# Wide attention on one core: scores and query/key projections from rounded halves instead of fp32

**Profiler page.** How to read it: one execution, slowest core, us unless ns; L and a number is a source line. 1 busy time by engine, 2 the same in 40 slices (tenths; PEclk the granted TensorE clock), 3 DMA queues, 4 the chain that set the end, 5 groups by cost and what they waited for, 6 DMA issues and landing times.

```text
span 1762.3 us, 29997 instructions
## 1 busy us (share of the span) xinstructions
PE 1375.6 (78%) x9690; PEld 1017.9 (58%) x9690; DVE 837.2 (48%) x2160; ACT 701.7 (40%) x1711; POOL 363.7 (21%) x389
## 2 busy tenths in 40 slices
PE   1559749999779999999999769659999469995880
PEld 0449726666456666666666559525666236664770
DVE  5452146664445555555455442235554335545542
ACT  0114305555246766666666314214444224452110
POOL 1335343330100000000000035322220100001646
PEclk9869969999889999999999769869999779996895
DMA  3325533430200000000010035432321033320462
GB/s 117 90 64 165 136 103 96 114 105 28 87 1 4 4 0 3 3 0 3 3 53 11 24 97 158 105 87 81 90 80 41 22 89 90 85 69 25 137 140 70
DMA packets 107528, 118.14 MB, mean 67 GB/s; under 512 B 17444, under 2 KB 85048, under 8 KB 106792
## 3 DMA queue, kind: packets, MB, share of 16 engines
q1 hardware_dynamic: 81176, 92.51, 17.6%
q0 software_dynamic: 7488, 15.35, 4.0%
q10 hardware_dynamic: 18768, 9.05, 1.7%
HBM read 84.08 MB, written 33.46 MB: 67 GB/s over the span
## 4 chain that ended last, share of the span: by engine, by line
PE 47%; DVE 15%; issue 14%; ACT 14%; DMA 4%; POOL 3%; SPq 2%; DVEq 1%; ACTq 0%; POOLq 0%
ACT shared L2357 7%; PE scores L701 6%; PE probs_ps L713 5%; ACT attn_work L2380 4%; PE probs_ps L1517 3%; PE probs_ps L1520 3%; PE mixed L1533 3%; PE scores L1497 3%; PE scores L1499 3%; DVE shared L2303 2%; PE scores L2190 2%; PE misc L2230 2%; DVE attn_neg_max L1730 2%; DVE wide_neg_max L2292 2%; PE misc L2176 1%
## 5 line engine op out<-in xcount | busy, mean ns | idle before, releaser
L1730 DVE TENSOR_REDUCE attn_neg_max<-scores 128x4 f32<-128x1024 f32 (+1 forms) x192 | 214.8, 1131 | 200.2 <-PE scores L1499 136.4
L1855 ACT ACTIVATE shared<-probs_ps 128x512 f32<-128x512 f32 (+1 forms) x384 | 196.0, 562 | 148.2 <-PE probs_ps L1520 145.6
L2357 ACT ACTIVATE shared<-scores,wide_neg_max 128x384 f32<-128x384 f32 x256 | 151.8, 593 | 162.1 <-DVE wide_neg_max L2292 115.8
L1520 PE MATMUL probs_ps<-attn_q,attn_k_own 128*128 128x256 f32 (+1 forms) x768 | 194.6, 364 | 0.0
L231 POOL TENSOR_SCALAR ln_var<-ln_mv 128x2 f32<-128x2 f32 (+2 forms) x41 | 9.4, 230 | 792.3 <-DVE ln_mv L223 770.2
L1100 POOL DMA_INDIRECT w_up<-moe_table_x,table_lists x138 | 132.6, 961 | 146.2 <-issue 70.6
L2292 DVE TENSOR_REDUCE wide_neg_max<-scores 128x1 f32<-128x384 f32 x256 | 130.6, 551 | 51.0 <-PE scores L2193 50.2
L1520 PEld LDWEIGHTS probs_ps<-attn_q,attn_k_own 128*128 128x128 f32 x768 | 145.4, 197 | 12.1
L701 PE MATMUL scores<-xnt_stage,w_up 128*128 128x256 f32 x552 | 136.1, 391 | 3.3 <-DVE xnt_stage L916 2.1
L1499 PE MATMUL scores<-attn_k_own,attn_q 128*128 128x512 f32 x256 | 136.6, 601 | 0.0
L1497 PE MATMUL scores<-attn_mask,ident_bf 128*128 128x512 bf16 x256 | 103.2, 403 | 38.6 <-DMA attn_k_own<-attn_rows_k 36.4
(11 more groups left out here) (274 smaller groups left out, 2337.6 us busy)
## 6 DMA issues: line engine op xcount, KB each, us to landing
w_up<-in_l_up SPq DMA_DIRECT2D x69, 256.0 KB, 2.5
attn_q<-attn_rows_q SPq DMA_DIRECT2D x48, 256.0 KB
attn_rows_k<-attn_work SPq DMA_DIRECT2D x96, 96.0 KB, 1.9
attn_rows_q<-attn_work SPq DMA_DIRECT2D x96, 96.0 KB, 1.9
attn_k_own<-attn_rows_k SPq DMA_DIRECT2D x192, 48.0 KB
moe_table_y<-w_up ACTq DMA_DIRECT2D x69, 128.0 KB
w_down<-in_l_down SPq DMA_DIRECT2D x2, 2048.0 KB, 7.9
attn_work<-in_l_mask SPq DMA_DIRECT2D x8, 512.0 KB, 4.2
```

The lines of the kernel that those rows point to most:

```text
L1520: ins = nc.tensor.matmul(heads[:, i, seen], self.m.k_own[:, s, g, 2 * pair + i, kt * P:(kt + 1) * P], self.m.q[:, s, g, seen], start=False ...
L1730: nc.vector.tensor_reduce(self.m.neg_max[:, qt, :, g], scores, AX.X, ALU.max, negate=True).then_inc(self.scores_drained.sem, 1)
L1855: nc.scalar.activation(out, scores, ACT.Exp, scale=float(1 / np.sqrt(HD))).then_inc(self.probs_drained.sem, 1)
L2357: nc.scalar.activation(self.probs[:, p % 2, n, :], k.scores[:, n, 0:S + MEM], ACT.Exp, bias=self.neg_max[:, p % 2, n:n + 1], accum_out=sel ...
```

**Starting point.**

| what | value |
|---|---|
| time, median of 3 runs | 1769.58 us (1767.07 to 1776.2) |
| profiled execution, own time | 1764.15 us |
| its span in the profile | 1762.3 us |
| TensorE (PE) busy | 1375.6 us, 78% |
| VectorE (DVE) busy | 837.2 us, 48% |
| ScalarE (ACT) busy | 701.7 us, 40% |
| wide attention, maxima L2292 | 256 x 551 ns |
| wide attention, exponentials L2357 | 256 x 593 ns |
| window 700 to 800 us: PE / DVE / ACT busy | 92.21 / 55.40 / 66.94 us |
| granted TensorE clock in that window | 1.00 |

**Computes.**

```python
# cut: layer L2 of the reference
x = x + tanh(g_xattn[2]) * attention(layernorm(x), ctx, ctx)
#   q = queries @ wq + bq            (128 -> 16 heads x 64)
#   k = concat(keys @ wk + bk, mk)   (256 keys of the context, 128 memory keys)
#   v = concat(values @ wv + bv, mv)
#   p = softmax(q k^T / sqrt(64))
#   out = (p v) @ wo + bo
```

**Modification.** Queries, keys, projection weights (of queries and keys), memory keys, normalised x and context are each kept as a high part rounded to the type `float32r` and a low part that holds the rest. Each of the products becomes three: high x high, high x low, low x high. ScalarE writes the high parts; VectorE subtracts them from the source and writes the low parts. For queries and keys this is a new step of VectorE in each unit (`v_qk`), and it is now that step that signals `misc` as drained. Once per batch the context and x are split too. The halves lie in buffers of the narrow attention, whose key buffer GpSimd therefore clears again before the next narrow attention (`clear_own`). The factor 1/8 on the queries moves into the weights. The transposition of the next batch's x moves from pair 5 to pair 6.

```diff
@@ clear_own, called first by GpSimd in the next narrow attention
+    def clear_own(self, pool, order):
+        nc = self.core.nc
+        order.mark(nc.gpsimd.memset(self.k_own[:].bitcast(F32), 0.0))
+        order.wait()
+        for i in range(GH):
+            ins = nc.gpsimd.memset(self.k_own[i * Q32:i * Q32 + 1, :, :, i, :].bitcast(F32), 1.0)
...
@@ class WideAttention, TensorE
+    def t_terms(self, out, first, second):
+        nc = self.k.nc
+        nc.tensor.matmul(out, first[0], second[0], start=True, stop=False)
+        nc.tensor.matmul(out, first[0], second[1], start=False, stop=False)
+        return nc.tensor.matmul(out, first[1], second[0], start=False, stop=True)
...
         pe.wait_ge(*self.misc_drained(n))
         if p == 0:
-            pe.wait_ge(*self.ctx_loaded(16 * (b + 1)))
-        nc.tensor.matmul(k.misc[:, 0:S], self.wq[:, p, :], self.xnt(b), start=True, stop=True)
-        nc.tensor.matmul(k.misc[:, S:2 * S], self.wk[:, p, :], self.ctx_t, start=True, stop=True)\
-            .then_inc(self.misc_full.sem, 1)
+            pe.wait_ge(*self.ctx_lo(b + 1))
+        self.t_terms(k.misc[:, 0:S], [self.w_halves[:, 0, h, p, :] for h in range(2)],
+                     [self.x_halves[:, h, :] for h in range(2)])
+        self.t_terms(k.misc[:, S:2 * S], [self.w_halves[:, 1, h, p, :] for h in range(2)],
+                     [self.ctx_halves[:, h, :] for h in range(2)]).then_inc(self.misc_full.sem, 1)
...
-        for j, r in enumerate(heads):
-            nc.tensor.matmul(k.scores[:, 2 * qt + j, 0:S], self.q[r, p % 2, qt * P:(qt + 1) * P],
-                             self.key[r, p % 2, :], start=True, stop=True)
-        for j, r in enumerate(heads):
-            nc.tensor.matmul(k.scores[:, 2 * qt + j, S:S + MEM], self.q[r, p % 2, qt * P:(qt + 1) * P],
-                             self.mem_k[r, p, :], start=True, stop=True).then_inc(self.scores_full.sem, 1)
+        terms = ((0, 0), (0, 1), (1, 0))
+        for n, (a, c) in enumerate(terms):
+            for j, r in enumerate(heads):
+                nc.tensor.matmul(k.scores[:, 2 * qt + j, 0:S], self.q[r, p % 2, a, qt * P:(qt + 1) * P],
+                                 self.key[r, p % 2, c, :], start=(n == 0), stop=(n == 2))
+        for n, (a, c) in enumerate(terms):
+            for j, r in enumerate(heads):
+                ins = nc.tensor.matmul(k.scores[:, 2 * qt + j, S:S + MEM], self.q[r, p % 2, a, qt * P:(qt + 1) * P],
+                                       self.mem_halves[r, c, p, :], start=(n == 0), stop=(n == 2))
+                if n == 2:
+                    ins.then_inc(self.scores_full.sem, 1)
...
@@ class WideAttention, VectorE
+    def v_qk(self, dve, b, p):
+        k, nc = self.k, self.k.nc
+        dve.wait_ge(*self.qk_hi(self.PAIRS * b + p + 1))
+        for out, ps, bias in ((self.q, k.misc[:, 0:S], self.bias[:, 2, p:p + 1]),
+                              (self.key, k.misc[:, S:2 * S], self.bias[:, 1, p:p + 1])):
+            ins = nc.vector.scalar_tensor_tensor(out=out[:, p % 2, 1, :], in0=ps, scalar=bias,
+                                                 in1=out[:, p % 2, 0, :].bitcast(F32), op0=ALU.add, op1=ALU.subtract)
+        ins.then_inc(self.misc_drained.sem, 1)
...
             self.v_max(dve, b, p)
             self.v_normalise(dve, order, b, p)
+            if end and not last:
+                self.v_ctx(dve, b + 1)
             if not (end and last):
+                self.v_qk(dve, *self.after_unit(b, p))
                 self.v_values(dve, (p + 1) % self.PAIRS, self.use(b, p, "v"))
+            if p == 6 and not last:
+                self.v_xnt(dve, b + 1)
...
+        self.v_weights(dve)
+        self.v_ctx(dve, 0)
+        self.v_xnt(dve, 0)
+        self.v_qk(dve, 0, 0)
         self.v_values(dve, 0, 2)
...
@@ class WideAttention, ScalarE
-        nc.scalar.activation(self.q[:, p % 2, :], k.misc[:, 0:S], ACT.Identity, scale=1.0 / 8,
-                             bias=self.bias[:, 2, p:p + 1])
-        nc.scalar.activation(self.key[:, p % 2, :], k.misc[:, S:2 * S], ACT.Identity, bias=self.bias[:, 1, p:p + 1])\
-            .then_inc(self.misc_drained.sem, 1)
+        nc.scalar.activation(self.q[:, p % 2, 0, :], k.misc[:, 0:S], ACT.Identity, bias=self.bias[:, 2, p:p + 1])
+        nc.scalar.activation(self.key[:, p % 2, 0, :], k.misc[:, S:2 * S], ACT.Identity, bias=self.bias[:, 1, p:p + 1])\
+            .then_inc(self.qk_hi.sem, 1)
```

More of the change, by code:

```diff
@@ L193, in __init__ @@
         self.experts_used = self.attention_done = None
+        self.own_used = False
         (self.loaded_consts, self.loaded_setup, self.loaded_row, self.loaded_ctx, self.loaded_x, self.loaded_small,
@@ L1368, in clear @@
         nc.gpsimd.memset(self.v[:, :, :, :, HD:HD + 1], 1.0).then_inc(self.zeroed.sem, 1)
+    def clear_own(self, pool, order):
[4 more added lines that the diff above has]
+            ins = nc.gpsimd.memset(self.k_own[i * Q32:i * Q32 + 1, :, :, i, :].bitcast(F32), 1.0)
+            if i < GH - 1:
+                order.mark(ins)
+        order.wait()
+        return ins
     def zero_rows(self, sp):
@@ L1444, in __init__ @@
         self.heads_taken = c("attn_heads_taken", 2)
+        self.own_cleared, core.own_used = (core.own_cleared if core.own_used else None), False
         self.wv, self.wo = w[:, 1024:1152], w[:, 1152:1280]
@@ L1973, in gpsimd @@
         k, nc = self.k, self.k.nc
+        if self.own_cleared:
+            self.m.clear_own(pool, order).then_inc(self.own_cleared.sem, 1)
+            pool.wait_ge(*self.own_cleared(1))
+            apart(pool, k)
         pool.wait_ge(*self.weights_loaded(48))
@@ L2073, in sync @@
         sp.wait_ge(*self.m.zeroed(1))
+        if self.own_cleared:
+            sp.wait_ge(*self.own_cleared(1))
+            apart(sp, k)
         for b in range(2):
@@ L2127, in __init__ @@
         self.mixed_t = work[:, 0:8]
-        self.q, self.key = work[:, 8:10], work[:, 10:12]
+        halves = memory.q[:].rearrange("p s g n -> p (s g) n").rearrange("p (w s h) n -> p w s h n", w=2, s=2)
+        self.q, self.key = halves[:, 0], halves[:, 1]
+        own = memory.k_own[:].rearrange("p s g i n -> p (s g i n)")
+        self.w_halves = own[:, 0:4096].rearrange("p (w h f n) -> p w h f n", w=2, h=2, n=P)
+        self.mem_halves = own[:, 4096:6144].rearrange("p (h f n) -> p h f n", h=2, n=P)
+        self.x_halves, self.ctx_halves = (own[:, at:at + 2 * S].rearrange("p (h n) -> p h n", h=2) for at in (6144, 6144 + 2 * S))
+        self.qk_hi, self.x_hi = c("wide_qk_hi", units), c("wide_x_hi", B)
+        self.ctx_hi, self.ctx_lo = c("wide_ctx_hi", B), c("wide_ctx_lo", B)
+        self.w_hi, self.w_lo = c("wide_w_hi", 3), c("wide_w_lo", 3)
+        core.own_cleared = c("attn_own_cleared", 1)
+        core.own_used = True
         self.v = work[:, 12:14].rearrange("p n (t d) -> p n t d", t=TPB)
@@ L2144, in use @@
         if name == "xnt":
-            return first + 12 + out
+            return first + 14 + out
         later = not isinstance(b, int) or b < B - 1
-        return first + 2 * p + (out if p else 0) + (1 if p > 5 and later else 0) + {"qk": 0, "v": 1}[name]
+        return first + 2 * p + (out if p else 0) + (1 if p > 6 and later else 0) + {"qk": 0, "v": 1}[name]
     def t_xnt(self, pe, b, n):
@@ L2157, in t_xnt @@
         ins.then_inc(self.misc_full.sem, 1)
-    def xnt(self, b):
-        return self.k.xnt[:, bass.ds(b * S, S)]
+    def t_terms(self, out, first, second):
[3 more added lines that the diff above has]
+        return nc.tensor.matmul(out, first[1], second[0], start=False, stop=True)
     def t_qk(self, pe, b, p, n):
@@ L2260, in t_batch @@
                 self.t_v(pe, (p + 1) % self.PAIRS, self.use(b, p, "v"))
-            if p == 5 and not last:
+            if p == 6 and not last:
                 self.t_xnt(pe, b + 1, self.use(b, p, "xnt"))
@@ L2277, in tensor @@
         self.t_xnt(pe, 0, 0)
+        pe.wait_ge(*self.w_lo(3))
         self.t_qk(pe, 0, 0, 1)
@@ L2305, in v_normalise, with v_xnt, v_ctx, v_weights @@
         ins.then_inc(self.probs_ready.sem, 1)
+    def v_qk(self, dve, b, p):
[6 more added lines that the diff above has]
+        ins.then_inc(self.misc_drained.sem, 1)
+    def v_xnt(self, dve, b):
+        k, nc = self.k, self.k.nc
+        dve.wait_ge(*self.x_hi(b + 1))
+        nc.vector.tensor_tensor(self.x_halves[:, 1, :], k.misc[:, 0:S], self.x_halves[:, 0, :].bitcast(F32), ALU.subtract)\
+            .then_inc(self.misc_drained.sem, 1)
+    def v_ctx(self, dve, b):
+        nc = self.k.nc
+        dve.wait_ge(*self.ctx_hi(b + 1))
+        nc.vector.tensor_tensor(self.ctx_halves[:, 1, :], self.ctx_t, self.ctx_halves[:, 0, :].bitcast(F32), ALU.subtract)\
+            .then_inc(self.ctx_lo.sem, 1)
+    def v_weights(self, dve):
+        nc = self.k.nc
+        for n, (w, out) in enumerate(((self.wq, self.w_halves[:, 0]), (self.wk, self.w_halves[:, 1]),
+                                      (self.mem_k, self.mem_halves))):
```

(17 more changed lines are left out.)

**Effect.** Slower: a run takes 11.6% more time than it did.

The changed kernel takes 1977.14 us (median of 4 runs, 1970.0 to 1983.11) against 1770.53 us (4 runs). The ratio is 1.1162, with a 95% interval of 1.1113 to 1.121: 207 us slower. The direction was as predicted, the size was not: 1977 us lies above the predicted range.

The account below looks back on a forecast made before the run. The prediction took a loop through all three engines, not TensorE's total, to bound the wide attention unit. It summed 1770 + 112 + 18 + 9 to about 1905 us and predicted 1900 us, 8 times in 10 between 1845 and 1945.

Parts of the forecast that it names:

- what bounds the unit: Wide attention: a loop through ScalarE, TensorE and VectorE sets the 7.09 us unit, not TensorE's total, though it is busiest.
- the loop's new length: Wide attention unit: two subtractions of about 0.41 us each free the PSUM tile 1.75 us later, 112 us over 64 units.
- the products save nothing: Scores of half a unit: between 0.3 us shorter and 0.4 longer, counted zero; the shorter projections lie off the loop.
- the clock, named and counted as zero: TensorE's longer gaps may lower its granted clock, then 1.00, which would add more time; no size given.
- the end of a batch, sized too small: Once per batch the projection waits for the context's low half behind the scalings: 2.5 us for 7 batches, 18 us.
- 112 + 18 + 9: Terms added to 1770 us: loop 112, batch waits 18, and 9 for splitting weights (4) and clearing the key buffer (5).
- the splitting of the weights: At the start, splitting the weights into halves adds some 4 us.
- The clearing of the key buffer: Clearing the key buffer adds some 5 us, mostly hidden in GpSimd's idle time.

**Why the prediction had the direction right and the size wrong.**

**The main cause.** Queries and keys leave a shared PSUM tile, and the value projection that refills it stands in TensorE's queue before the next scores. The change lets the tile go only after two subtractions of VectorE, which stand in its queue behind four scalings. That lengthens the loop of every unit, and the longer wait of TensorE brings its clock down. With only these subtractions added to the kernel before, all products still in fp32, the kernel took 1962.5 us, 194 us more than the 1768.5 us without them; the full change cost 207 us. With the rounded products kept and the subtractions left out it took 1821.3 us. Of these runs, the one with only the subtractions was measured once.

**Right: what bounds the unit.** The prediction said that a loop through ScalarE, TensorE and VectorE sets the unit and not TensorE's total, though TensorE was 92% busy. The runs show it: with the subtractions left out and three rounded products in place of each fp32 one, the usual unit went back to 6.78 us, as before the change; with eight products added to TensorE's work in each unit of the changed kernel, it stayed at 8.49 us, the length that the changed kernel's units have at the upper clock.

**Right: the loop's new length.** The tile was to come free 1.75 us later, 112 us over 64 units. It came free 1.77 us after ScalarE's drain instead of 0.05 us, and the unit at the upper clock went from 6.79 to 8.49 us (the unit of 7.09 us that the prediction read is one in which VectorE also takes the statistics of a layer norm): 63 distances of 1.70 us are 107 us. The two subtractions took 0.87 us of the estimated 0.82.

**Right: the products save nothing.** Three rounded products for one fp32 product were counted as zero. The scores of half a unit took 0.86 us before and 0.84 us after, and the unit at the upper clock took 8.50 us with rounded products and with fp32 products behind the same delay.

**Wrong: the clock, named and counted as zero.** This is the step that failed. The prediction said that the longer gaps may lower the clock, and put no price on it. Over the stage the granted clock fell from 1.00 to 0.81. TensorE's wait before the value projection had grown from 0.42 us to 2.3 us in the usual unit at the upper clock (2.0 us on average over the 56 units with such a wait); the products at the lower level then lengthened the loop themselves, so that usual units took up to 11.0 us instead of 8.5. Filling that wait with eight unused fp32 products brought the clock to 0.97, the units to 8.49 us and the time from 1977 to 1923 us: so 54 us went with the clock, and the 0.97 leaves some of its cost in. That the wait did it and not the new products is shown twice. With fp32 products and the same delay the clock fell to 0.84; with the rounded products and no delay it kept 0.96. The Trainium skill's page "TensorE: Matmul & The Clock Gate" says in Part 1 that the lower level is the default and that activity of the array releases it; the traces agree, as the stage with added work had the higher clock and the shorter time.

**Wrong: the end of a batch, sized too small.** The prediction gave 2.5 us to each of the 7 batch ends where the projection waits for the context's low half behind VectorE's scalings, 18 us in all, an estimate without a row. With the subtractions of queries and keys left out, the stage was still 519.5 us instead of 476.3 us, 43 us longer, nearly all of it there: the distance at a batch end went from 6.8 us to 11.8 to 13.1 us. TensorE waited 4.30 us in the one read, and the projections and the mixing behind it then ran at the lower clock, 0.21 us from product to product instead of 0.12 us. With the context's split moved ahead of the scalings, together with the subtractions, TensorE waited 1.57 us in the one read, and the distance was 7.8 to 9.4 us: the place in VectorE's queue had made the wait. In the changed kernel itself these seven distances grew by 41 us, of which 12 are the 1.70 us of the loop: 29 us, about 4 us each instead of 2.5.

The three terms add up: 107 us for the loop at the upper clock, 43 us for the batch ends, 54 us for the clock are 204 us, the growth of the stage (476.3 to 680.5 us). With TensorE's wait filled the stage took 626.8 us, 150 us more than before the change, which is 107 + 43. The split between the last two is not sharp, since the batch ends hold some of the clock's cost themselves. Counted from the other side, the stage with only the subtractions grew by 190 us: 107 for the loop and 83 beyond it, with the clock at 0.84, which leaves 14 us for all the rest of the change. Either way the unpriced clock, about 54 to 83 us, is the larger part of the miss. The prediction's own terms, 112 + 18 + 9, come to 139 us and so to 1909 us, not about 1905; that slip doesn't matter here.

**Minor terms.** From the first normalisation to the first reciprocal the changed kernel took 3.5 us more than the one before, and 2.6 us more with the subtractions of queries and keys left out; the prediction gave 4 us to the splitting of the weights there. The clearing of the key buffer, put at 5 us and mostly hidden, was not tried alone, and no cost of it is seen: from the last reciprocal to the end it is 780 us before, 784 us after, and 787 us in the run with only the subtractions added, which doesn't clear the buffer.

**What to carry to other kernels.**

When a change moves work from the busiest engine to a less busy one, look at where the new step stands in the order of hand-overs: a step of 0.87 us on an engine that was half idle cost 1.7 us per unit, because its queue put it behind other work and the release of a shared buffer waited for both. Price TensorE's longer wait twice, once as the wait and once as the time that its other products take at the lower clock; the kernel before kept 1.00 over the stage with waits of 0.42 us, this one had 0.81 with waits of up to 2.3 us per unit, and of about 4 us at the batch ends. If such a step can't be avoided, try it ahead of the other work in its engine's queue: with the subtractions and the split of the context both moved ahead of the scalings, the changed kernel went from 1977 to 1897 us in one run.

**What the runs showed of the hardware.**

- Adding unused products to TensorE's queue made a kernel faster (1977.1 to 1922.9 us), since the granted clock over the stage rose from 0.81 to 0.97.
- The clock fell without TensorE ever being idle for most of a unit. With fp32 products and the two subtractions, the longest idle stretch of TensorE between the first and the last reciprocal was 2.4 us, and the usual unit had one wait of about 2 us in 8.5 to 9.9 us: the stage's mean clock was 0.84. With waits of about 1.5 us in units of 7.8 us it was 0.90.
- A rounded product of 128 by 128 weights and 256 columns starts 0.12 us after the one before at the upper clock (813.50 to 813.62 us in the trace after), and an fp32 product takes 0.43 us (two records, 700.79 to 701.22 us in the trace before). Three rounded ones for one of fp32 are thus 0.36 for 0.43 us. With products of 64 rows, two heads at a time, even that is gone over a whole group: six took 0.46 us where four records of fp32 took 0.54, but for the 128 memory keys six took 0.38 where four took 0.32 (818.63 to 819.47 us in the trace after, 711.41 to 712.27 us in that before).
